# Masks ahead of paired score tiles, combine weights in two fp32r parts, and a small constant added on GpSimd

**Profiler page.** One profiled execution on the slowest core, in us unless ns is written; L12 is line 12 of the kernel. 1 busy time (PEld: TensorE's weight loads), 2 busy tenths in 40 slices (PEclk: granted clock), 3 DMA queues, 4 the chain that ended last, 5 costly groups with the idle time before them and its releaser, 6 DMA issues.

```text
span 162.5 us, 3258 instructions
## 1 busy us (share of the span) xinstructions
PE 143.9 (89%) x840; PEld 83.0 (51%) x842; DVE 106.7 (66%) x543; ACT 91.4 (56%) x177; POOL 82.9 (51%) x115
## 2 busy tenths in 40 slices
PE   6992996895989899989998999899989998976991
PEld 1541434634665475547545764576366545635540
DVE  2317323356729986888698879868985868592761
ACT  0311316325388577767775776677569846871830
POOL 3757737759742784488448746873640240043000
PEclk9999999997599999999999999999999999996598
DMA  4610100100000001101110001010100010010011
GB/s 100 181 19 2 24 8 4 24 10 0 18 16 4 2 10 24 32 0 20 18 32 0 20 16 34 0 24 8 32 0 0 6 29 0 4 32 0 0 32 32
DMA packets 7966, 3.33 MB, mean 21 GB/s; under 512 B 7122, under 2 KB 7314, under 8 KB 7954
## 3 DMA queue, kind: packets, MB, share of 16 engines
q1 hardware_dynamic: 6544, 1.68, 4.5%
q0 software_dynamic: 1024, 1.05, 3.3%
q10 hardware_dynamic: 386, 0.46, 1.0%
HBM read 2.14 MB, written 1.05 MB: 20 GB/s over the span
## 4 chain that ended last, share of the span: by engine, by line
PE 56%; issue 14%; POOL 12%; DVE 7%; DMA 6%; ACT 2%; POOLq 1%; DVEq 0%; ACTq 0%
PE bS L555 10%; PE bY L669 9%; DMA rows<-table,ids_now 5%; POOL rows L293 4%; PE bS L635 4%; PE bO L581 4%; PE bS L636 4%; PE bX L576 4%; PE bM L615 3%; POOL rstd L311 3%; PE bM L607 3%; ACT x2T L404 2%; PE bT L530 2%; PE bG L539 2%; PE bS L560 2%
## 5 line engine op out<-in xcount | busy, mean ns | idle before, releaser
L293 POOL DMA_INDIRECT rows<-table,ids_now x32 | 33.4, 1044 | 9.4 <-issue 8.5
L311 POOL TENSOR_TENSOR rstd<-var,powers 128x4 f32<-128x4 f32 x16 | 16.6, 1039 | 29.2 <-DVE var L843 29.1
L555 PE MATMUL bS<-xT,gT 64*128 64x128 f32 (+3 forms) x64 | 25.7, 481 | 0.0
L411 ACT ACTIVATE probs<-bS,row_max 128x128 f32<-128x128 f32 (+3 forms) x32 | 16.8, 524 | 15.1 <-DVE row_max L869 15.0
L418 ACT ACTIVATE pT<-bX 128x128 f32<-128x128 f32 (+3 forms) x32 | 14.0, 436 | 18.0 <-PE bX L576 17.9
L425 ACT ACTIVATE hg<-bS,b_col 128x512 f32<-128x512 f32 x32 | 21.1, 690 | 2.2 <-PE bS L636 1.9
L869 DVE TENSOR_REDUCE row_max<-bS 128x1 f32<-128x128 f32 (+3 forms) x32 | 15.3, 485 | 6.1 <-PE bS L560 6.0
L669 PE MATMUL bY<-hs,w_sb 128*64 128x256 f32 x128 | 19.3, 408 | 0.0
L635 PE MATMUL bS<-x2T,w_hi 128*128 128x512 f32 x32 | 18.3, 570 | 0.0
L440 ACT ACT_TABLE_LOAD x14 | 18.0, 1283 | 0.2
L576 PE MATMUL bX<-cf,probs 128*128 128x128 f32 x80 | 16.1, 303 | 1.5 <-ACT pT L418 1.2
(11 more groups left out here) (114 smaller groups left out, 253.8 us busy)
## 6 DMA issues: line engine op xcount, KB each, us to landing
out<-stream SPq DMA_DIRECT2D x8, 128.0 KB, 2.0
rows<-table,ids_now POOLq DMA_INDIRECT x32
cb_f<-const_b ACTq DMA_DIRECT2D x1, 384.0 KB, 4.1
w_f<-w SPq DMA_DIRECT2D x2, 128.0 KB
cf<-const SPq DMA_DIRECT2D x1, 196.0 KB, 2.5
b_f<-b SPq DMA_DIRECT2D x9, 2.0 KB
w_sb<-w SPq DMA_DIRECT2D x1, 128.0 KB
wqkv<-w_qkv ACTq DMA_DIRECT2D x1, 48.0 KB
```

Source lines behind the costliest of these rows:

```text
L293: pool.indirect_dma_start(out=rows[:, q, :], out_offset=None, in_=table, in_offset=bass.IndirectOffsetOnAxis(ap=ids_now[:, q:q + 1], axis= ...
L311: pool.tensor_tensor(n["rstd"][:, :], n["var"][:, :], powers[:, 0:Q], ALU.pow).then_inc(mine.sem, 1)
L411: act.activation(probs[:, q, 0:n], bS[q % 2][:, 0:n], ACT.Exp, bias=row_max[:, q:q + 1])\
L555: pe.matmul(bS[q % 2][:, 0:n], gT[rows, at:at + P], xT[rows, 0:n], start=True, stop=False)
```

**Starting point.**

| | before |
|---|---|
| time, median of 3 runs (range) | 162.92 us (162.88 to 163.36) |
| the profiled execution: its time, its span | 164.3 us, 162.5 us |
| TensorE matmul busy (PE) | 143.9 us, 89% |
| VectorE busy (DVE) | 106.7 us, 66% |
| ScalarE busy (ACT) | 91.4 us, 56% |
| GpSimd busy (POOL) | 82.9 us, 51% |
| chain that ended last, by engine | PE 56%, issue 14%, POOL 12%, DVE 7%, DMA 6%, ACT 2% |

**Computes.**

```python
h = W[x] + positional                                   # [8, 512, 64]
n1 = layernorm(h, eps=1e-5)
q, k, v = split(n1 @ W_qkv + b_qkv)
h = h + softmax(causal(q @ k.T / 8)) @ v @ W_proj + b_proj
t = layernorm(h, eps=1e-5)
rw, re = top_k(softmax(t @ router.T), 2); rw = rw / max(rw.sum(), 1e-12)
y = t
for e in range(8):
    y = y + combine[:, e:e+1] * (gelu(t @ w1[e] + b1[e]) @ w2[e] + b2[e])
out = h + y
```

**Change tried.**

- The mask product comes first and opens the score bank: it is as wide as the tile and multiplies the identity by a slice of a row of zeros with the mask block in it. The score product then adds to it and closes it. The tiles are issued in pairs: mask 0, mask 1, score 0, score 1, and later mask 2, mask 3, score 2, score 3. What a bank's first writer waits for moves from the score to the mask.
- The combine weights are kept as two fp32r parts of 8 columns instead of three bf16 parts of 32 padded columns. Two of VectorE's routing steps go. The transposes, the spread and the second bias work on 16 rows instead of 96; the second bias is an fp32 product. The splitting of the second bias in the set-up goes, and so do seven of nine loads of it.
- The addition of 1e-5 to the variance moves from VectorE to GpSimd, in front of the power.

```diff
-                pool.wait_ge(dve.sem, dve.at(b, 3))
+                pool.wait_ge(dve.sem, dve.at(b, 2))
+                pool.tensor_tensor(n["var"][:, :], n["moments"][:, :, 1], eps[:, :], ALU.add).then_inc(mine.sem, 1)
+                pool.wait_ge(mine.sem, mine.at(b, 1))
                 pool.tensor_tensor(n["rstd"][:, :], n["var"][:, :], powers[:, 0:Q], ALU.pow).then_inc(mine.sem, 1)
...
+            def mask_tile(b, q):
+
                 if q >= 2:
                     pe.wait_ge(exped.sem, exped.at(b, q - 1))
                 elif has(b - 2):
                     pe.wait_ge(gelued.sem, gelued.at(b - 2, q + 3))
                 elif has(b - 1):
                     pe.wait_ge(exped.sem, exped.at(b - 1, q + 3))
                 n = (q + 1) * P
+                at = 2 * P - key_at(q, q)
+                pe.matmul(bS[q % 2][:, 0:n], ident_b, mask_row[:, at:at + n], start=True, stop=False)
...
-                pe.matmul(bS[q % 2][:, 0:n], gT[rows, at:at + P], xT[rows, 0:n], start=True, stop=False)
-
-            def mask_tile(q):
-
-                at = key_at(q, q)
-                pe.matmul(bS[q % 2][:, at:at + P], ident_b, mask, start=False, stop=True).then_inc(scored.sem, 1)
+                pe.matmul(bS[q % 2][:, 0:n], gT[rows, at:at + P], xT[rows, 0:n], start=False, stop=True)\
+                    .then_inc(scored.sem, 1)
...
-                    last = pe.transpose(ct_ps[0:KB, q * P:q * P + P],
-                                        comb_part[:, q, :, :].rearrange("p n k -> p (n k)"), ident_b)
+                    last = pe.transpose(ct_ps[:, q * P:q * P + P],
+                                        comb_part[:, q, :, :].rearrange("p n e -> p (n e)"), ident)
...
-                pe.matmul(w_bank[a][:, :], select[0:KB, a, :], cT[:, :], start=True, stop=True)\
+                pe.matmul(w_bank[a][:, :], select[:, a * P:a * P + P], cT[:, :], start=True, stop=True)\
...
-                    last = pe.matmul(bY[h * D:h * D + D, 0:T // 2], b2_rows[:, :], cT[:, h * T // 2:(h + 1) * T // 2],
+                    last = pe.matmul(bY[h * D:h * D + D, 0:T // 2], b2_rows[:, :], cT[:, h * T // 2:(h + 1) * T // 2].bitcast(F32),
...
             def body(i, par):
                 if has(i):
+                    mask_tile(i, 0)
+                    mask_tile(i, 1)
                     score_tile(i, 0)
-                    mask_tile(0)
                     score_tile(i, 1)
-                    mask_tile(1)
...
                     turn_probs(i, 0)
-                    score_tile(i, 2)
-                    mask_tile(2)
+                    mask_tile(i, 2)
                 if peeled(i, 0):
                     keep_clock(2)
                 if has(i):
+                    mask_tile(i, 3)
+                    score_tile(i, 2)
                     score_tile(i, 3)
-                    mask_tile(3)
...
-                yield
-                if has(b - 1):
-                    dve.wait_ge(ln_pool[k].sem, ln_pool[k].at(b - 1, 3 - 2 * k))
-                dve.wait_ge(mine.sem, mine.at(b, 2))
-                dve.tensor_tensor(n["var"][:, :], n["moments"][:, :, 1], eps[:, :], ALU.add).then_inc(mine.sem, 1)
                 if k == 0:
                     yield
                     centre(k, b)
...
+                done(dve.tensor_tensor(comb_part[:, :, 0, :].bitcast(F32R), comb_e[:, :, :],
+                                       inv[:, :, :].to_broadcast([P, Q, E]), ALU.mult), 13)
                 yield
                 after(13)
-                done(dve.tensor_tensor(comb_rest[:, :, :], comb[:, :, :], comb_part[:, :, 0, 0:E],
-                                       ALU.subtract), 14)
-                yield
-                after(14)
-                done(dve.tensor_copy(comb_parts(1), rest), 15)
-                yield
-                after(15)
-                done(dve.tensor_tensor(comb_parts(2), rest, comb_parts(1), ALU.subtract), 16)
+                done(dve.tensor_tensor(comb_part[:, :, 1, :], comb[:, :, :], comb_part[:, :, 0, :], ALU.subtract), 14)
...
-                dve.tensor_copy(cT[:, :], ct_ps[0:KB, :]).then_inc(ct_ready.sem, 1)
+                dve.tensor_copy(cT[:, :], ct_ps).then_inc(ct_ready.sem, 1)
```

More of the change, by code:

```diff
@@ L46 @@
 SPLIT = 3
-KG = 32
-KB = SPLIT * KG
+PARTS = 2
+KG = PARTS * E
 EPS = 1e-5
@@ L93, in build @@
         mask = cb[:, C_MASK:C_MASK + P]
-        select = cb[:, C_SEL:C_SEL + PAIRS * P].rearrange("k (a m) -> k a m", a=PAIRS)
+        spread_f = cb_f[0:KG, C_SEL:C_SEL + PAIRS * P]
+        select = sb("select", [KG, PAIRS * P], F32R)
         idx = sb("idx", [P, B * Q], I32)
@@ L113, in build @@
         w2_sb = sb("w2_sb", [P, PAIRS, D])
[L114 to L117, removed]
+        b2_rows = sb("b2_rows", [KG, D])
         powers = sb("powers", [P, Q + 1])
@@ L121, in build @@
         blank = sb("blank", [P, T], BF16)
+        mask_row = sb("mask_row", [P, T], BF16)
         stream = sb("stream", [P, B, Q, D])
@@ L154, in build @@
         comb = sb("comb", [P, Q, E])
-        comb_rest = sb("comb_rest", [P, Q, E])
-        comb_part = sb("comb_part", [P, Q, SPLIT, KG], BF16)
-        cT = sb("cT", [KB, T], BF16)
+        comb_part = sb("comb_part", [P, Q, PARTS, E])
+        cT = sb("cT", [KG, T], F32R)
         hg = sb("hg", [P, PAIRS, T])
@@ L170, in build @@
         l_ps = bM[:, Q * DO:Q * DO + Q * 2 * E].rearrange("p (q h e) -> p q h e", q=Q, h=2)
-        ct_ps = bM[:, 0:T // 2].bitcast(BF16)
+        ct_ps = bM[0:KG, :]
         o_ps = bM[:, 0:Q * DO].rearrange("p (q d) -> p q d", q=Q)
@@ L177, in build @@
         s_blank = sem("s_blank")
+        s_mask = sem("s_mask")
         s_idx, s_cf, s_cbf, s_cb = sem("s_idx"), sem("s_cf"), sem("s_cbf"), sem("s_cb")
@@ L180, in build @@
         s_half = sem("s_half")
-        s_zeroed = sem("s_zeroed")
         s_ones = sem("s_ones")
@@ L189, in build @@
         embedded = steps("embedded")
-        ln_dve = [steps("ln1_dve", 4), steps("ln2_dve", 5)]
-        ln_pool = [steps("ln1_pool", 3), steps("ln2_pool", 3)]
+        ln_dve = [steps("ln1_dve", 3), steps("ln2_dve", 4)]
+        ln_pool = [steps("ln1_pool", 4), steps("ln2_pool", 4)]
         resid = steps("resid")
@@ L205, in build @@
         routed_ps = steps("routed_ps")
-        route = steps("route", 16)
+        route = steps("route", 14)
         route_exp = steps("route_exp")
@@ L223, in build @@
         PREP_W1, PREP_B2 = PREP_ATT + 1, PREP_ATT + 2
-        PREP_ALL = PREP_B2 + 6 + SPLIT
+        PREP_ALL = PREP_B2 + 2
         Z_AT = [(0, 0), (1, 0), (1, 1), (0, 1)]
@@ L270, in _ @@
             sp.dma_start(b1_col[:, :], b1).then_inc(s_moew, 16)
[L271 to L275, removed]
+            for part in range(PARTS):
+                sp.dma_start(b2_rows[part * E:part * E + E, :], b2).then_inc(s_moew, 16)
             out_v = out.rearrange("b (q p) d -> b p q d", q=Q)
@@ L315, in normalise_1 @@
                 pool.wait_ge(ln_dve[0].sem, ln_dve[0].at(b))
-                pool.wait_ge(ln_pool[0].sem, ln_pool[0].at(b, 1))
+                pool.wait_ge(ln_pool[0].sem, ln_pool[0].at(b, 2))
                 if has(b - 2):
@@ L336, in split_2 @@
                     .then_inc(mine.sem, 1)
-                pool.wait_ge(mine.sem, mine.at(b, 2))
+                pool.wait_ge(mine.sem, mine.at(b, 3))
                 pool.tensor_tensor(xs2[:, :, 1, :], xn2[:, :, :], xs2[:, :, 0, :], ALU.subtract)\
@@ L344, in _ @@
             pool.memset(blank[:, :], 0.0).then_inc(s_blank, 1)
+            pool.memset(mask_row[:, :], 0.0).then_inc(s_blank, 1)
             pool.memset(powers[:, 0:Q], -0.5).then_inc(s_half, 1)
@@ L347, in _ @@
             pool.memset(eps[:, :], EPS).then_inc(s_half, 1)
-            pool.memset(b2_f[:, :], 0.0).then_inc(s_zeroed, 1)
             pool.wait_ge(s_idx, 16)
@@ L352, in _ @@
             gather(0)
-            pool.memset(comb_part[:, :, :, :], 0.0).then_inc(s_zeroed, 1)
             pool.memset(xn1[:, :, :, :, D - 1:D], 1.0).then_inc(s_ones, 1)
@@ L357, in _ @@
             embed(0)
+            pool.wait_ge(s_blank, 2)
+            pool.wait_ge(s_cb, 1)
+            pool.tensor_copy(mask_row[:, 2 * P:3 * P], mask).then_inc(s_mask, 1)
             def body(i, par):
@@ L390, in _ @@
             act.activation(cb[:, :], cb_f[:, :], ACT.Copy).then_inc(s_cb, 1)
-            act.wait_ge(s_moew, 16 * 15)
+            act.wait_ge(s_moew, 16 * 8)
             act.activation(w1_hi[:, :], w1_f[:, :], ACT.Copy).then_inc(s_w1hi, 1)
@@ L540, in project_g @@
                           start=True, stop=True).then_inc(g_ps.sem, 1)
-            def score_tile(b, q):
-                if q == 0:
-                    pe.wait_ge(g_sb.sem, g_sb.at(b))
+            def mask_tile(b, q):
                 if q >= 2:
@@ L552, in score_tile @@
                 n = (q + 1) * P
+                at = 2 * P - key_at(q, q)
+                pe.matmul(bS[q % 2][:, 0:n], ident_b, mask_row[:, at:at + n], start=True, stop=False)
+            def score_tile(b, q):
+                if q == 0:
```

(42 more changed lines are left out.)

**Effect.** The kernel now needs 13.8% more time.

The changed kernel takes 187.64 us (median of 4 runs, 184.97 to 189.44) against 163.14 us before: a ratio of 1.138, 95% interval 1.124 to 1.152. The forecast was 164.4 us.

A forecast was written before the change was run, and what follows sets the result against it. The loop was taken as bound by TensorE in program order, with short waits on a ScalarE and VectorE chain; -0.3 + 0.2 + 0.3 + 0.05 gave +0.25 us a turn, 1.5 us over six turns: 164.4 us, range 161.3 to 166.2.

The forecast's parts named there:

- Start-up and tail are barely touched, so six or so turns of the loop carry the sum: Whole kernel: the change acts almost only in the loop, +0.25 us a turn, 1.5 us over six turns.
- The sum: Each turn of the loop: -0.3 + 0.2 + 0.3, with 0.05 as an allowance, is +0.25 us.
- The tile 2 scores: Second score pair: behind tile 3's mask they begin near 101.3 instead of 100.28 us; 0.3 us a turn reaches the copy.
- The first pair of masks and scores: Tiles 0 and 1: tile 1's mask waits for the last gelu ahead of both first scores, so nothing is counted.
- VectorE's two routing steps that go: Ahead of turning the weights, where TensorE idles 0.31 us: a gain of 0.3 us a turn, the rest hidden behind TensorE.
- The second bias in fp32: Second bias products, from bf16 to fp32: two took 0.23 us, four fp32 ones of that width 0.86 us; +0.2 us a turn.
- The wider copy and transposes of the weights: Copy of the combine weights in each turn: 0.05 us as an allowance for its being wider.
- The small constant on GpSimd: The small constant moved to GpSimd: neutral, no term in the sum.
- the forecast direction: Whole kernel: slower, chance 0.62; faster by over 0.3% 0.28, within 0.3% 0.10.

**Why the prediction was wrong.**

The main cause of the 24.5 us is the height of the combine weights' products. The spread is the product with a 0/1 matrix that lays the combine weights over the rows of the hidden layer, four times in a turn of the loop; the second bias is multiplied by the same weights. The change cut the contraction of both from 96 rows to 16, between products of 64 and 128 rows. With the operands padded with zeros to 128 rows and the types, columns and order kept, the kernel took 169.0 us instead of 187.6, so 18.6 of the 24.5 us went with the height. This has two parts:

- Borders. At the full clock each 16-row spread took 0.42 us instead of 0.22, and the untouched 128-row product behind it 0.43 instead of 0.24, because its weights were no longer loaded under the matmul ahead. That is 1.0 us a turn between the first spread and the first mask, and 0.15 for the second layer behind the bias (1.01 us instead of 0.86). At 32 rows (zeros below) the same prices were paid: turns of 17.7 us, 179.1 us in all. At 128 rows these were gone. The last spread of a turn also went from 0.22 to 0.42 us, but it stayed there at 128 rows (0.29 at 128 rows with the masks put back behind their scores): in the new order it comes directly behind score products of 64 rows, so this 0.2 is not the price of its own low height.
- The clock. From 32 rows to 16 the time went from 179.1 to 187.6 us with the turns at the full clock equally long (17.7 us): in the changed kernel the granted clock fell from 2.4 to 1.2 GHz in five stretches of the profiled execution, with 32 rows in two, where the kernel before loses it as well (the second turn and the end). Its mean was 0.88 to 0.92 in the four runs of the changed kernel and 0.96 to 0.98 in the four with 32 rows. In the loop it fell while the profile shows TensorE busy without a gap. With the masks put back behind their scores the kernel took 201.7 us (192.4 to 205.5), and in the profiled, slowest execution the clock fell in every turn.

Point by point:

- *"Start-up and tail are barely touched, so six or so turns of the loop carry the sum"* assumed that the clock would stay. It did not; the turn behind the last full one, in the tail, alone went from 13.61 us at a clock of 1.00 to 16.42 us at 0.82. That was the largest omission beside the next: the 8.5 us between 32 rows and 16.
- The sum had no term for the spreads, which the change leaves at 512 columns but cuts from 96 rows to 16; it put the height at nothing without a reason. That is the step that failed: +1.0 us a turn between the first spread and the first mask and +0.15 behind the bias, and with them the clock.
- The tile 2 scores now stand behind the mask of tile 3, which waits for the exponential of tile 1; forecast at +0.3 us a turn: right, and for the reason given. The stretch from the turned probabilities to ScalarE's next copy of the second norm's transposes took 3.05 us before and 3.41 after. Put alone into the kernel before, the new order took 164.54 us against 163.58, within the noise, with +0.3 us in later turns (15.94 against 15.63 in the mean of five).
- The first pair of masks and scores, counted as nothing because the mask of tile 1 would wait for the last gelu: it saved 0.31 us a turn (1.36 to 1.05 us). That wait did not show here, where the slow spreads come first; at 128 rows it did, and the stretch from the first spread to the last one, which holds the pair, took 3.10 us there against 3.18 before. So without the low height the count of nothing was nearly right. Why the pair itself is shorter, the runs do not show.
- VectorE's two routing steps that go, forecast at -0.3 us: -0.09. The stretch from the copy of the second norm's transposes to the turning of the weights went from 5.29 to 5.20 us: the load of the weights no longer waits 0.31 us for VectorE, but 0.17 us of idle time ahead of it stayed.
- The second bias in fp32, forecast at +0.2 us: its four matmul instructions took 0.58 us where two in bf16 took 0.23, so +0.35, at 128 rows as at 16. The mechanism was right, the size was off: the forecast took half of the 0.86 us of a run of eight fp32 instructions of the second layer, while a run of four of them, elsewhere in the same turn of the kernel before, took 0.58.
- The wider copy and transposes of the weights, an allowance of 0.05: +0.38 us. The transposes took 0.55 us instead of 0.42, and VectorE's copy of 16 x 512 to fp32r 0.68 us against 0.42 for 96 x 512 in bf16; the attention's projection then waited for it.
- The small constant on GpSimd was called neutral. It was in every run made from the changed kernel and was not tried alone.

Apart from height, the change still costs: with 128 rows everywhere it stands 3.2% (2.3 to 4.1) above the kernel before, with turns of 16.84 us in the mean of five against 15.63. That is +1.2 us where +0.25 was forecast. The chain of one such turn (16.89 against 15.76 us) has the copy and transposes of the weights (+0.37), the fp32 bias (+0.35), the last spread behind the 64-row scores (+0.2) and the tile 2 scores (+0.36), less 0.15 elsewhere. So the forecast direction, slower, was right even without the height, but 169.0 us is still above the forecast range, which ended at 166.2.

Open is how height and order act on the clock. A bf16 spread of 24 rows in the kernel before kept the clock in the loop from the third turn on, an fp32r spread of 16 rows kept it in all turns from the fourth on as long as the bias had 128 rows, and both at 16 rows lost it. Busy time in the profile includes what is lost at the borders, such as the 0.2 us behind a spread; but these borders cost the same at 32 rows, where the clock held, so they alone do not explain it. Added rows with other values than zeros were not tried. What was measured is where it falls, not by what rule.

**What to carry to other kernels.**

Before making a contraction shorter, look at the heights of the products ahead of it and behind it: a 16-row fp32r product between 128-row ones paid 0.2 us for itself and 0.2 us for its neighbour at 512 columns, and zero rows up to the neighbours' height took that back at no cost in columns. Price a change on TensorE with the granted clock in the sum, turn by turn; this kernel held 1.00 in the loop with products of 32 rows and lost it with the same products at 16. And when two parts of a change are in one diff, do not add them: here the new order of masks and scores cost nothing measurable alone, and in the presence of the low products the kernel was 14 us faster with it by the medians (7.4 by the fastest runs).

**What the runs showed of the hardware that was not expected.**

- A matmul of 16 or 32 rows and 512 columns in fp32r, between products of 128 rows, was dearer than one of 128 rows: 0.42 against 0.23 us in the chain of waits. A 128-row spread directly behind 64-row scores took 0.42 us too, and 0.29 behind a 128-row mask. The Trainium skill, "TensorE: Matmul & The Clock Gate", section "Why this matters for your kernels", says that a single product with a contraction of 32 takes as long as one of 128. Here that did not hold between products of another height, the border included; the measurement decides.
- The granted clock fell to 0.50 while PE was busy 2.00 of 2.00 us. With 32 rows instead of 16, of which the added ones held zeros in the weights, it stayed at 1.00 in the loop from the third turn on.
- VectorE's copy out of PSUM took 0.68 us for 16 partitions and 0.42 us for 96, both of 512 columns: the copy with fewer partitions was the slower one, and the other difference between the two is the type (float32 to fp32r against bf16 to bf16).
